# A conditioned layer norm and gated MLP on eight cores: the head reordered on every engine, and the first two chunks of the up projection taken by halves in four banks

## The chip, the cores and the metric

The kernel runs on all 8 NeuronCores of one Trainium2 chip. Each core computes 512 of the 4096 tokens; the cores exchange nothing. The metric is the device time of the slowest core in microseconds (us). A core has five engines with queues of their own: TensorE (PE), VectorE (DVE), ScalarE (ACT), GpSimd (POOL) and SyncE (SP), which here issues the loads and nearly all the stores. They meet only at semaphores.

## The reference

```python
# first layer: x (tokens, 512), cond (128)
out = (x - mean) * rsqrt(var + 1e-5) * weight + bias
x   = (out + tanh(cond @ lin_w.T + lin_b)) * weight + bias
# second layer
scale = cond @ norm_w.T + 1
h = x * (scale * rsqrt(mean(x * x) + 1e-6))
val, gate = split(h @ up_w.T)               # 2048 each
h = val * gelu(gate)
hq = act_quant(h)                           # 127 / max|h| of the token, rounded
wq = weight_quant(down_w)                   # -1, 0 or 1 times mean|w|
y  = hq @ wq.T + x
```

## The kernel before

A core holds its 512 tokens as four tiles of 128 tokens (`t` 0 to 3); tiles 0 and 1 are the first half, 2 and 3 the second. The up projection runs over 16 chunks `j`; a chunk has 128 columns of gate and 128 of val. To keep float32 accuracy with float16 products, weights and z are each split into a high and a low float16 part, and three partial products are added in PSUM (`parts`, L264: high by high, low weight by high z, high weight by low z). A gate or a val is thus 12 matmuls (3 parts by 4 slices `k` of the 512 inputs), of 256 columns for a half and of 512 for all tokens.

**The head** (until chunk 2's products) has four strands.

- x: `layer_stats` and `layer_mean` (L540 to L546, DVE) give mean and variance; `tile_rstd` (L495, POOL) the inverse root; `centre` and `first_layer` (L548, L554, DVE) write the first layer's result over x; `add_squares` (L395, ACT) sums squares; `tile_rms` and `normalise` (L499, L503, POOL) write z; `turn_z` (L254, PE) transposes it, 4 transposes a tile, into the two banks turn_ps; `z_hi` (L398, ACT) and `z_lo` (L561, DVE) write the two float16 parts of one half, four pieces each.
- The shift vector that `first_layer` adds: `add_lin_b` (L568, DVE) on four small products, a tanh on ACT (L441), `shift_vector`, `add_shift` (DVE), `spread_col` (L248, PE).
- The scale of z: products with norm_w (L337), `own_z_max`, a transpose (L343), `z_max`, `z_powers`, `z_scales` (DVE). `z_hi` waits for it.
- The weights of each chunk: `load_up` (SP), `sum_weights` (L406, ACT: sum of absolute values), `spread_wsum(g)` (L238, PE: a transpose that brings the sums of group g's chunks to every partition, in the bank wsum_ps), `weight_max` and `weight_scale` (L601, L607, DVE), `w_hi` (L414, ACT), `w_lo` (L624, DVE), and `weight_deq` (L616). Groups 0 to 3 are the chunks 0 to 3 one by one (`GROUPS`, L48).

All this is written out by hand as one order for each engine (PE L325 to L358, ACT L440 to L454, POOL L507 to L518, DVE L711 to L751, SP L213 to L221). An engine takes its instructions strictly in that order, and one that waits holds up all behind it. `keep_warm` (L320) puts products of no use, of 512 columns, between PE's others.

**The units.** `units` (L75) lists what PE takes from there on: chunks 0 and 1 for the first half, chunks 0 and 1 for the second half, chunks 2 to 11 for all tokens, then chunks 12 to 15 for each half. For unit u the gate goes to bank gate_ps[u % 2] and the val to val_ps[u % 2], ACT computes gelu (L463) and DVE `gated` (L630) multiplies. PE's gate of unit u waits until `gated(u-2)` is done (L362). Tables tell beside which unit the weights of later chunks are summed (`sum_beside`), scaled (`scale_beside`) and split (`split_beside`).

After the chunks come the token maxima (`grow_hmax`, DVE, and `turn_hmax`, L281, PE), the rounding of h, the down projection on PE (L315) and the output. The down weights are rounded on POOL from the middle of the kernel on.

## Time and profile before

| | us |
|---|---|
| median of 3 runs (130.24 to 131.03) | 130.77 |
| the profiled execution, its own time | 130.96 |
| its span on core 7, the slowest | 129.3 |
| spans of the eight cores | 127.4 to 129.3 |
| PE busy on core 7 | 113.4 |
| DVE, ACT, POOL busy | 95.4, 70.0, 34.1 |
| PE's first product of the up projection starts at | 20.42 |
| chunk 2's first product starts at | 34.33 |

All later numbers are of core 7. The profiled execution is 1.66 us longer than its span (what lies before the first and after the last instruction) and 0.19 us above the median of the runs.

### The profile page before, as it was taken

What the parts mean: (1) busy time and instruction counts of PE and PEld (TensorE: products, weight loads), DVE (VectorE), ACT (ScalarE), POOL (GpSimd) and SP (SyncE); (2) the same over time, 40 slices, a digit from 0 to 9 for tenths busy, and PEclk for the clock granted to TensorE, in tenths of its full rate; (3) what the DMA queues carried; (4) which work ended last, traced back from release to release, by engine and by line L of the source; (5) the groups of instructions that cost most, each with busy time, mean ns of one, the idle gap of its engine ahead of it and who ended that gap; (6) DMA issues with size and microseconds to landing.
All of it is one profiled execution on the core that took longest, in us unless ns stands there. A gap on an engine that the chain in (4) does not pass through costs nothing.

```text
span 129.3 us, 2370 instructions; the slowest of 8 cores (127.4 to 129.3 us)
## 1 busy us (share of the span) xinstructions
PE 113.4 (88%) x687; PEld 70.6 (55%) x687; DVE 95.4 (74%) x174; ACT 70.0 (54%) x119; POOL 34.1 (26%) x46
## 2 busy tenths in 40 slices
PE   0342999699999999999999999999997899999990
PEld 0332755498744454444544445448886698644560
DVE  1036996845784146673848999999999888999991
ACT  0007697777747789798585965253212015533910
POOL 2002688700000000000003714624699300000340
PEclk9999999999999999999999999999999999999998
DMA  3799994100689999988353200000000000000035
GB/s 74 134 302 316 313 310 127 51 8 0 172 191 265 288 295 316 291 293 198 132 162 92 77 3 0 0 0 5 0 0 0 0 5 3 0 0 0 0 134 195
DMA packets 5196, 15.36 MB, mean 119 GB/s; under 512 B 704, under 2 KB 960, under 8 KB 5184
## 3 DMA queue, kind: packets, MB, share of 16 engines
q1 hardware_dynamic: 5040, 15.08, 39.4%
q8 instruction: 6, 0.10, 0.3%
q10 hardware_dynamic: 144, 0.13, 0.3%
q14 instruction: 6, 0.05, 0.1%
HBM read 14.16 MB, written 1.05 MB: 118 GB/s over the span
## 4 chain that ended last, share of the span: by engine, by line
PE 69%; POOL 7%; DVE 6%; issue 5%; DMA 5%; ACT 3%; SPq 1%; DVEq 0%; POOLq 0%; ACTq 0%
PE val_ps L276 30%; PE gate_ps L276 29%; DMA x<-x 5%; PE turn_ps L315 4%; POOL z L505 3%; PE val_ps L315 2%; POOL rms L493 2%; POOL radicand L491 2%; DVE hmax_part L646 2%; PE wsum_ps L245 1%; DVE h L690 1%; DVE hmax L648 1%; ACT L441 1%; ACT h L430 1%; PE val_ps L251 1%
## 5 line engine op out<-in xcount | busy, mean ns | idle before, releaser
L276 PE MATMUL gate_ps<-zT,w_up 128*128 128x256 f16 (+1 forms) x264 | 46.0, 321 | 0.4
L276 PE MATMUL val_ps<-zT,w_up 128*128 128x256 f16 (+1 forms) x264 | 45.4, 321 | 0.0
L276 PEld LDWEIGHTS gate_ps<-zT,w_up 128*128 128x128 f16 x264 | 25.7, 98 | 17.4 <-issue 1.6
L276 PEld LDWEIGHTS val_ps<-zT,w_up 128*128 128x128 f16 x264 | 25.8, 98 | 14.4
L463 ACT ACTIVATE gelu<-gate_ps,w_deq 128x256 f32<-128x256 f32 (+1 forms) x22 | 12.5, 570 | 32.5 <-PE gate_ps L276 29.8
L627 DVE SCALAR_TENSOR_TENSOR w_up<-w_raw,wscale,w_up 128x1024 f16<-128x1024 f32 x16 | 21.3, 1334 | 6.1 <-ACT w_up L417 6.0
L529 POOL TENSOR_SCALAR down_raw<-down_raw,dmean 128x1024 f32<-128x1024 f32 x8 | 11.3, 1414 | 44.2 <-DVE dmean L655 44.2
L634 DVE SCALAR_TENSOR_TENSOR h<-val_ps,w_deq,gelu 128x256 f32<-128x256 f32 (+1 forms) x22 | 13.2, 600 | 8.0 <-PE val_ps L276 8.0
L417 ACT ACTIVATE w_up<-w_raw,wscale 128x1024 f16<-128x1024 f32 x16 | 18.1, 1137 | 0.9 <-DVE wscale L611 0.9
L411 ACT ACTIVATE w_up<-w_raw 128x1024 f16<-128x1024 f32 x16 | 16.7, 1047 | 0.7 <-DMA w_raw<-up 0.7
L523 POOL TENSOR_SCALAR w_down<-down_raw 128x1024 f16<-128x1024 f32 x8 | 8.7, 1095 | 13.2 <-DVE down_raw L661 13.2
L646 DVE TENSOR_REDUCE hmax_part<-h 128x512 f32<-128x1536 f32 (+1 forms) x5 | 9.7, 1930 | 0.2 <-DVE h L634 0.2
L423 ACT ACTIVATE w_down<-down_raw 128x1024 f16<-128x1024 f32 x8 | 8.3, 1043 | 0.0
L536 POOL TENSOR_TENSOR x<-z,x 128x512 f32<-128x512 f32 x2 | 2.5, 1270 | 19.3 <-ACT z L438 19.3
L315 PE MATMUL turn_ps<-w_down,q 128*128 128x512 f16 x32 | 7.4, 379 | 0.0
L441 ACT ACT_TABLE_LOAD x1 | 1.3, 1283 | 10.0 <-DVE cond_col L570 10.0
L315 PE MATMUL val_ps<-w_down,q 128*128 128x512 f16 (+1 forms) x32 | 6.5, 325 | 0.1
L430 ACT ACTIVATE h<-h 128x512 f32<-128x512 f32 x6 | 3.8, 625 | 5.3 <-DVE h L690 5.3
L330 PE MATMUL small_ps<-vec_col,w_down 128*128 128x1 f32 x8 | 1.8, 351 | 5.2 <-DVE cond_col L716 5.2
L661 DVE TENSOR_SCALAR down_raw<-down_raw 128x1024 f32<-128x1024 f32 x8 | 6.3, 792 | 0.0
L251 PE MATMUL val_ps<-ident,cond_col 128*128 128x128 f32 x8 | 2.2, 428 | 4.3 <-DVE cond_col L579 4.3
L690 DVE TENSOR_TENSOR h<-h,small_ps 128x512 f32<-128x512 f32 x8 | 5.3, 677 | 0.1
(90 smaller groups left out, 113.9 us busy)
## 6 DMA issues: line engine op xcount, KB each, us to landing
w_raw<-up SPq DMA_DIRECT2D x16, 512.0 KB, 7.6
down_raw<-down SPq DMA_DIRECT2D x8, 512.0 KB, 6.4
x<-x SPq DMA_DIRECT2D x4, 256.0 KB, 6.5
out<-x SPq DMA_DIRECT2D x3, 256.0 KB, 2.3
w_down<-lin_wt SPq DMA_DIRECT2D x1, 256.0 KB, 3.4
w_down<-norm_wt SPq DMA_DIRECT2D x1, 256.0 KB, 7.1
out<-x SPq DMA_DIRECT2D x1, 128.0 KB, 2.4
out<-x ACTq DMA_DIRECT2D x1, 128.0 KB, 2.1
```

The source lines that it names most:

```text
L276: mm = nc.tensor.matmul(bank[:, toks], w_up[:, j % UP_SLOTS, w_part, g, k, :], zT[:, z_part, k, toks], start=(n == 0 and k == 0), stop=(n ...
L315: mm = nc.tensor.matmul(y_ps[n][:, cols], q[:, j, t * P:(t + 1) * P], w_down[:, j, cols], start=(j == 0), stop=(j == J - 1))
L411: nc.scalar.activation(w_up[:, c % UP_SLOTS, 0].rearrange("p g k f -> p (g k f)"), w_raw[:, c % RAW_SLOTS, :], ACT.Abs, scale=2.0 / W_TOP, ...
L417: nc.scalar.activation(w_up[:, c % UP_SLOTS, 0].rearrange("p g k f -> p (g k f)"), w_raw[:, c % RAW_SLOTS, :], ACT.Copy, scale=wscale[:, c ...
L423: nc.scalar.activation(w_down[:, 2 * i:2 * i + 2, :], down_raw[:, 2 * i:2 * i + 2, :], ACT.Abs, accum_out=dsum[:, i:i + 1]).then_inc(dsum_ ...
L463: nc.scalar.activation(gelu[:, u % 2, toks], gate_ps[u % 2][:, toks], ACT.Gelu, scale=w_deq[:, j:j + 1]).then_inc(gelu_done, 1)
L523: nc.gpsimd.tensor_scalar(w_down[:, 2 * i:2 * i + 2, :], down_raw[:, 2 * i:2 * i + 2, :], 1.0, -ROUND, ALU.mult, ALU.add).then_inc(down_re ...
L529: nc.gpsimd.tensor_scalar(piece, piece, dmean[:, 2:3], ROUND, ALU.mult, ALU.add).then_inc(down_rounded, 1)
L627: nc.vector.scalar_tensor_tensor(lo, w_raw[:, c % RAW_SLOTS, :], wscale[:, c:c + 1], hi, ALU.mult, ALU.subtract).then_inc(w_lo_done, 1)
L634: nc.vector.scalar_tensor_tensor(h[:, j, toks], val_ps[u % 2][:, toks], w_deq[:, j:j + 1], gelu[:, u % 2, toks], ALU.mult, ALU.mult).then_ ...
L646: nc.vector.tensor_reduce(hmax_part[:, toks], run, AX.X, ALU.max, apply_absolute_value=True).then_inc(hmax_part_done, 1)
L690: nc.vector.tensor_tensor(group, group, qs_ps[hf][:, 0:HALF].rearrange("p (o t) -> p o t", o=1).to_broadcast([P, QG, HALF]), ALU.mult).the ...
```

## The change

On every engine the head is written in another order.

- SP: x's tiles 2 and 3 are loaded behind norm_w and chunk 0's weights. The loads of chunks 2 to 5, which followed at once, now wait: chunk 2's for `w_hi(0)`, chunk 3's for `z_hi(0)`, chunk 4's for all of chunk 0's gate (gate_ready 1), chunk 5's for all of chunk 1's gate (gate_ready 2).
- DVE: tile 0 goes through statistics, mean and `centre` before tile 1's statistics; `add_lin_b` no longer stands behind tile 1's; tile 3's `first_layer` stands before `w_lo(0)`; `weight_max(1)` stands behind `z_lo(0)`.
- ACT: a tanh of one column whose result nobody reads is put at the start, so that the table load stands there; `sum_weights` 0 and 1 come later, `sum_weights(2)` and `w_hi(2)` stand behind `z_hi(1)` and before the first gelu.
- PE: eight `keep_warm` products, now on zeros, at the very start. `spread_wsum(1)` moves from before `turn_z(0)` to behind all of chunk 0's products of the first half, `spread_wsum(2)` behind those of the second.
- POOL: `tile_rms(0)` and `normalise(0)` stand before `tile_rstd(2)`.
- Chunks 0 and 1 are one unit each for all tokens. Their products are still taken by halves, but gate and val of both keep a bank each (gate_ps0, val_ps0, gate_ps1, val_ps1) until both halves are in, and each partial product is taken for gate and val in turn (`early_products`). Their gelu and `gated` run once, on 512 columns. There are 20 units where there were 22.
- From chunk 2 on the gate of unit u waits for the gelu of unit u-2 and only the val for `gated(u-2)`.

```diff
-WARM = [3, 2, 3]
+WARM = [8, 2, 2, 3]
...
-    units = [(j, half) for half in halves for j in range(EARLY)]
-    units += [(j, both) for j in range(EARLY, J - LATE)]
+    units = [(j, both) for j in range(J - LATE)]
     units += [(j, half) for half in halves for j in range(J - LATE, J)]
...
-    split_beside = {c + 1: [c] for c in range(EARLY, 10)} | {11: [10, 11], 12: [12], 13: [13], 14: [14], 15: [15]}
-    sum_beside = {1: [4], 2: [5], 4: [6], 5: [7, 8], 6: [9], 7: [10], 8: [11], 9: [12], 10: [13, 14], 11: [15]}
+    split_beside = {c - 1: [c] for c in range(3, 10)} | {9: [10, 11], 10: [12], 11: [13], 12: [14], 13: [15]}
+    sum_beside = {0: [4], 1: [5], 2: [6], 3: [7, 8], 4: [9], 5: [10], 6: [11], 7: [12], 8: [13, 14], 9: [15]}
...
-            for t in range(T - 1):
-                load_x(t)
+            load_x(0)
+            load_x(1)
             sp.dma_start(norm_sb, norm_wt).then_inc(norm_loaded, 16)
             load_up(0)
-            load_x(T - 1)
-            for c in range(1, RAW_SLOTS):
-                load_up(c)
-            for u in range(3, J - 4):
+            load_x(2)
+            load_x(3)
+            load_up(1)
+            sp.wait_ge(w_hi_done, 1)
+            load_up(2)
+            sp.wait_ge(z_hi_done, K)
+            load_up(3)
+            sp.wait_ge(gate_ready, 1)
+            load_up(4)
+            sp.wait_ge(gate_ready, 2)
+            load_up(5)
+            for u in range(1, J - LATE - 2):
...
+            def early_products(j, n, hf):
+
+                wait_split(j, n)
+                last = n == len(parts) - 1 and hf == 1
+                gate_mm = product(j, 0, n, halves[hf], gate_ps[j])
+                if last:
+                    gate_mm.then_inc(gate_ready, 1)
+                if n == 0 and hf == 0:
+                    pe.wait_ge([centred, x1_ready][j], T)
+                val_mm = product(j, 1, n, halves[hf], val_ps[j])
+                if last:
+                    val_mm.then_inc(val_ready, 1)
...
-            spread_wsum(0)
-            pe.wait_ge(warm_ones_ready, 1)
-            keep_warm(WARM[0])
+            keep_warm(WARM[2])
             pe.wait_ge(zmax_own, 1)
             nc.tensor.transpose(zmax_row[:, 0:P], zs[:, 0:1].to_broadcast([P, P]), ident[:, :]).then_inc(zmax_spread, 1)
+            turn_z(0)
+            spread_wsum(0)
+            keep_warm(WARM[3])
+            turn_z(1)
+            for n in range(len(parts)):
+                early_products(0, n, 0)
             spread_wsum(1)
-            turn_z(0)
-            keep_warm(WARM[1])
-            turn_z(1)
-            spread_wsum(2)
-            keep_warm(WARM[2])
...
+            for n in range(len(parts)):
+                early_products(1, n, 0)
             for t in range(TH, T):
                 turn_z(t)
-
-            for u, (j, toks) in enumerate(units[1:], 1):
-                if u >= 2:
-                    pe.wait_ge(h_done, u - 1)
+            for j in range(EARLY):
+                for n in range(len(parts)):
+                    early_products(j, n, 1)
+                if j == 0:
+                    spread_wsum(2)
+
+            for u, (j, toks) in enumerate(units):
+                if u < EARLY:
+                    continue
+                pe.wait_ge(gelu_done, u - 1)
                 up_products(u, 0, gate_ps[u % 2], gate_ready)
...
+            act.wait_ge(warm_zeros_ready, 1)
+            nc.scalar.activation(table_col[:, :], warm_zeros[:, 0:1], ACT.Tanh)
             act.wait_ge(shift_step, 1)
             nc.scalar.activation(cond_col[:, 3, :], cond_col[:, 2, :], ACT.Tanh).then_inc(tanh_done, 1)
-            sum_weights(0)
             add_squares(0)
             add_squares(1)
...
-            sum_weights(1)
+            sum_weights(0)
+            add_squares(2)
             w_hi(0)
-            sum_weights(2)
-            add_squares(2)
             z_hi(0)
             add_squares(3)
+            sum_weights(1)
             w_hi(1)
+            z_hi(1)
+            sum_weights(2)
+            w_hi(2)
             sum_weights(3)
...
             layer_stats(0)
-            layer_stats(1)
+            layer_mean(0)
             add_lin_b()
-            layer_stats(2)
             shift_vector()
-            layer_mean(0)
-            layer_mean(1)
-            layer_mean(2)
             add_shift()
             centre(0)
+            layer_stats(1)
+            layer_mean(1)
+            first_layer(0)
             centre(1)
-            first_layer(0)
             first_layer(1)
+            layer_stats(2)
+            layer_mean(2)
+            own_z_max()
+            centre(2)
+            z_max()
+            z_powers()
+            first_layer(2)
+            weight_max(0)
+            weight_scale(0)
+            z_scales()
             layer_stats(3)
...
             w_lo(0)
-            first_layer(3)
             z_lo(0)
             weight_deq(0)
+            weight_max(1)
+            weight_scale(1)
             w_lo(1)
+            weight_deq(1)
+            z_lo(1)
             weight_max(2)
-            weight_deq(1)
+            weight_scale(2)
+            weight_deq(2)
+            w_lo(2)
```

PE's order around the sums of chunk 1's weights. Before, after the transpose that spreads the scale of z (L343), the row L245 is `spread_wsum(1)`:

```order
L343 MATMUL small_ps<-ident,zs 128x128 [waits zmax_own]
L245 MATMUL wsum_ps<-ident,wsum 128x128 [waits wsum_ready,wmax_ready]
L261 MATMUL turn_ps0<-ident,z 128x128 [waits z_ready]
L261 MATMUL turn_ps0<-ident,z 128x128
L261 MATMUL turn_ps1<-ident,z 128x128 x2
L323 MATMUL gate_ps1<-warm_ones 128x512 x2
L261 MATMUL turn_ps0<-ident,z 128x128 [waits z_ready]
```

Now; the first two rows are the third partial product of chunk 0's gate, and wsum_ps is `spread_wsum(1)`:

```order
L280 MATMUL gate_ps0<-zT,w_up 128x256 [waits w_hi_done,z_lo_done]
L280 MATMUL gate_ps0<-zT,w_up 128x256 [waits z_lo_done] x3
L280 MATMUL val_ps0<-zT,w_up 128x256 x4
L253 MATMUL wsum_ps<-ident,wsum 128x128 [waits wsum_ready,wmax_ready]
L280 MATMUL gate_ps1<-zT,w_up 128x256 [waits w_hi_done,z_hi_done]
L280 MATMUL gate_ps1<-zT,w_up 128x256 [waits z_hi_done] x3
L280 MATMUL val_ps1<-zT,w_up 128x256 [waits x1_ready]
L280 MATMUL val_ps1<-zT,w_up 128x256 x3
```

The spread of chunk 1's sums stood ahead of every product, and now stands behind the eight that wait for z_lo and right before chunk 1's own first product, which waits for w_hi.

ACT's order from chunk 1's `w_hi` on, before (L417 is `w_hi(1)`, L403 `z_hi(1)`):

```order
L417 ACTIVATE w_up<-w_raw,wscale 128x1024 [waits wscale_ready,wsum_ready]
L411 ACTIVATE w_up,wsum<-w_raw 128x1024 [waits raw_loaded3]
L463 ACTIVATE gelu<-gate_ps0,w_deq 128x256 [waits gate_ready,w_deq_ready]
L403 ACTIVATE zT<-turn_ps0,zs 128x256 [waits turned,z_scale_ready]
L403 ACTIVATE zT<-turn_ps0,zs 128x256
L403 ACTIVATE zT<-turn_ps1,zs 128x256 x2
L463 ACTIVATE gelu<-gate_ps1,w_deq 128x256 [waits gate_ready,w_deq_ready]
L411 ACTIVATE w_up,wsum<-w_raw 128x1024 [waits raw_loaded4]
```

Now, from `sum_weights(1)` (the first row) on; the two L448 rows are `w_hi` of chunks 1 and 2:

```order
L442 ACTIVATE w_up,wsum<-w_raw 128x1024 [waits raw_loaded1]
L448 ACTIVATE w_up<-w_raw,wscale 128x1024 [waits wscale_ready,wsum_ready]
L434 ACTIVATE zT<-turn_ps0,zs 128x256 [waits turned,z_scale_ready]
L434 ACTIVATE zT<-turn_ps0,zs 128x256
L434 ACTIVATE zT<-turn_ps1,zs 128x256 x2
L442 ACTIVATE w_up,wsum<-w_raw 128x1024 [waits raw_loaded2]
L448 ACTIVATE w_up<-w_raw,wscale 128x1024 [waits wscale_ready,wsum_ready]
L442 ACTIVATE w_up,wsum<-w_raw 128x1024 [waits raw_loaded3]
L498 ACTIVATE gelu<-gate_ps0,w_deq 128x512 [waits gate_ready,w_deq_ready]
L442 ACTIVATE w_up,wsum<-w_raw 128x1024 [waits raw_loaded4]
L498 ACTIVATE gelu<-gate_ps1,w_deq 128x512 [waits gate_ready,w_deq_ready]
```

`z_hi(1)` now stands right behind `w_hi(1)`; `sum_weights(2)`, `w_hi(2)` and `sum_weights(3)` stand between it and the first gelu, which before came ahead of `z_hi(1)`. `w_hi(3)`, not shown, follows behind the sums of chunk 5.

SP's order at the start, before, from x's first tiles on:

```order
L202 DMA x1<-x 128x512 x3
L217 DMA w_down<-norm_wt 128x512
L207 DMA w_raw<-up 128x1024
L202 DMA x1<-x 128x512
L207 DMA w_raw<-up 128x1024 x5
L207 DMA w_raw<-up 128x1024 [waits w_lo_done]
L210 DMA down_raw<-down 128x1024 [waits h_done]
```

Now:

```order
L202 DMA x1<-x 128x512 x2
L217 DMA w_down<-norm_wt 128x512
L207 DMA w_raw<-up 128x1024
L202 DMA x1<-x 128x512 x2
L207 DMA w_raw<-up 128x1024
L207 DMA w_raw<-up 128x1024 [waits w_hi_done]
L207 DMA w_raw<-up 128x1024 [waits z_hi_done]
L207 DMA w_raw<-up 128x1024 [waits gate_ready] x2
L207 DMA w_raw<-up 128x1024 [waits w_lo_done]
L210 DMA down_raw<-down 128x1024 [waits h_done]
```

Five loads of w_raw that had no wait are now one without, and four behind waits on ACT and PE.

## Rows read from the trace of the kernel before

**Rows 1.** The page: span, and busy time of each engine.

```profile
span 129.3 us, 2370 instructions; the slowest of 8 cores (127.4 to 129.3 us)
...
PE 113.4 (88%) x687; PEld 70.6 (55%) x687; DVE 95.4 (74%) x174; ACT 70.0 (54%) x119; POOL 34.1 (26%) x46
```

**Rows 2.** The chain that ended last: start us, us, what.

```profile
9.96 1.28 ACT L441
...
15.20 0.20 POOL radicand L491
...
16.27 0.69 POOL z L505
...
18.87 1.30 POOL radicand L491
...
23.88 1.78 POOL z L505
...
26.53 1.31 PE gate_ps L276 x12
```

**Rows 3.** PE's timeline: start us, us, operation, count, idle time before, releaser.

```profile
14.98 1.49 PE L323 MATMUL gate_ps<-warm_ones 128*128 128x512 f16 x3
...
17.05 0.45 PE L245 MATMUL wsum_ps<-ident,wsum 128*128 128x128 f32 x1
...
19.59 0.81 PE L323 MATMUL gate_ps<-warm_ones 128*128 128x512 f16 x3
20.42 1.82 PE L276 MATMUL gate_ps<-zT,w_up 128*128 128x256 f16 x8
...
25.90 0.63 PE L261 MATMUL turn_ps<-ident,z 128*128 128x128 f32 x4 [1.19 <-POOL z L505]
26.36 1.47 PE L276 MATMUL gate_ps<-zT,w_up 128*128 128x256 f16 x12
...
34.33 2.75 PE L276 MATMUL gate_ps<-zT,w_up 128*128 128x512 f16 x12
...
100.83 0.41 PE L286 MATMUL turn_ps<-ident,hmax 128*128 128x128 f32 x2 [1.29 <-DVE hmax L648]
```

**Rows 4.** DVE's timeline in the head.

```profile
6.99 0.69 DVE L542 BATCH_NORM_STATS2 stats<-x 128x6 f32<-128x512 f32 x1 [2.01 <-DMA x<-x]
...
9.74 0.14 DVE L570 TENSOR_TENSOR cond_col<-small_ps,vec_col 128x4 f32<-128x4 f32 x1
...
12.16 1.41 DVE L551 SCALAR_TENSOR_TENSOR x<-x,mean_var,val_ps 128x512 f32<-128x512 f32 x2
13.48 1.40 DVE L558 SCALAR_TENSOR_TENSOR x<-x,rstd,val_ps 128x512 f32<-128x512 f32 x2
...
18.25 0.28 DVE L605 TENSOR_REDUCE wmax<-wsum_ps 128x1 f32<-128x129 f32 x1
...
18.72 0.14 DVE L611 TENSOR_SCALAR wscale<-wmax 128x1 int32<-128x1 int32 x1
...
18.84 1.27 DVE L627 SCALAR_TENSOR_TENSOR w_up<-w_raw,wscale,w_up 128x1024 f16<-128x1024 f32 x1
...
21.77 1.65 DVE L564 SCALAR_TENSOR_TENSOR zT<-turn_ps,zs,zT 128x256 f16<-128x256 f32 x4
```

**Rows 5.** ACT's timeline.

```profile
12.13 1.06 ACT L411 ACTIVATE w_up<-w_raw 128x1024 f16<-128x1024 f32 x1 [0.67 <-DMA w_raw<-up]
...
16.70 1.14 ACT L417 ACTIVATE w_up<-w_raw,wscale 128x1024 f16<-128x1024 f32 x1
...
19.80 1.57 ACT L403 ACTIVATE zT<-turn_ps,zs 128x256 f16<-128x256 f32 x4 [0.31 <-PE turn_ps L261]
...
37.29 0.69 ACT L463 ACTIVATE gelu<-gate_ps,w_deq 128x512 f32<-128x512 f32 x1 [2.39 <-PE gate_ps L276]
```

**Rows 6.** Loads of a chunk's weights: one alone (15 to 21 us), all sixteen's median.

```profile
w_raw<-up SPq DMA_DIRECT2D x1, 512.0 KB, 4.3
...
w_raw<-up SPq DMA_DIRECT2D x16, 512.0 KB, 7.6
```

More of the change, by code:

```diff
@@ L264, in _, with product @@
             parts = [(0, 0), (1, 0), (0, 1)]
-            def up_products(u, g, bank, done, some=range(len(parts))):
-                j, toks = units[u]
-                for n in some:
-                    w_part, z_part = parts[n]
-                    if g == 0 and j not in [c for c, _ in units[:u]]:
-                        pe.wait_ge([w_hi_done, w_lo_done][w_part], j + 1)
-                    for k in range(K):
-                        if g == 0 and u in (0, EARLY) and n != 1:
-                            pe.wait_ge([z_hi_done, z_lo_done][z_part], K * (toks.stop // HALF - 1) + k + 1)
-                        mm = nc.tensor.matmul(bank[:, toks], w_up[:, j % UP_SLOTS, w_part, g, k, :], zT[:, z_part, k, toks],
-                                              start=(n == 0 and k == 0), stop=(n == len(parts) - 1 and k == K - 1))
-                if some[-1] == len(parts) - 1:
-                    mm.then_inc(done, 1)
+            def product(j, g, n, toks, bank):
+                w_part, z_part = parts[n]
+                for k in range(K):
+                    if j < EARLY and g == 0:
+                        pe.wait_ge([z_hi_done, z_lo_done][z_part], K * (toks.stop // HALF - 1) + k + 1)
+                    mm = nc.tensor.matmul(bank[:, toks], w_up[:, j % UP_SLOTS, w_part, g, k, :], zT[:, z_part, k, toks],
+                                          start=(n == 0 and k == 0), stop=(n == len(parts) - 1 and k == K - 1))
+                return mm
@@ L281, in turn_hmax, with up_products @@
+            def up_products(u, g, bank, done):
+                j, toks = units[u]
+                for n in range(len(parts)):
+                    if g == 0 and toks.start == 0:
+                        wait_split(j, n)
+                    mm = product(j, g, n, toks, bank)
+                mm.then_inc(done, 1)
             def turn_hmax(hf):
@@ L322, in keep_warm @@
                 for i in range(n):
-                    nc.tensor.matmul(gate_ps[1][:, :], warm_ones[:, 0:P], warm_ones[:, :], start=True, stop=True)
+                    nc.tensor.matmul(gate_ps[1][:, :], warm_zeros[:, 0:P], warm_zeros[:, :], start=True, stop=True)
+            pe.wait_ge(warm_zeros_ready, 1)
+            keep_warm(WARM[0])
             pe.wait_ge(ones_ready, 1)
@@ L466, in _ @@
                     sum_weights(c)
-                if u == 0:
-                    z_hi(1)
                 for i in down_sum_beside.get(u, []):
```

70 lines of the change are left out of this document (29 added, 41 removed).

## The prediction

> **What bounds the kernel now.** I read the page first: PE is busy 113.4 of 129.3 us and the next engine, DVE, 95.4 [rows 1]. Then the chain that ended last: up to 26 us it runs over DVE, ACT and POOL, from 26.53 on over PE's products, with one stop near the end, where PE idles 1.29 us for DVE's hmax before it takes the token maxima at 100.83 [rows 2, 3]. So the time is the moment at which PE runs without gaps, plus the products still to do then. From chunk 2 on the change leaves every table as it was, chunk by chunk. I therefore compare one moment: the start of chunk 2's first product, 34.33 now [rows 3]. What lies behind it (95.0 us of span, 1.66 around it) I carry over.
>
> Up to there PE needs 96 products of 256 columns, at 1.31 us for 12 [rows 2], 0.109 each: 10.5 us, the same in both orders. The first product starts at 20.42, chunk 2 at 34.33 [rows 3], so 13.9 - 10.5 = 3.4 us are pacing by z_hi, transposes, spreads and 1.19 us of waiting for tile 3's z. That wait has a cause of its own: POOL took 1.30 us for a radicand at 18.87 and 1.78 for tile 3's z at 23.88 [rows 2], against 0.20 and 0.69 for others of the kind; the first began 0.03 us behind a `w_lo` on DVE (18.84, 1.27 us long, [rows 4]), the second beside the next `w_lo`.
>
> **The first product comes earlier.** x's tile 0 has the same two loads ahead of it, so DVE starts its statistics at 6.99 again [rows 4]. `add_lin_b` started at 9.74 behind tile 1's statistics and now follows tile 0's: 6.99 + 0.69, a small mean, about 7.9. The table load of 1.28 us stood between it and the shift [rows 2]; it now runs at the start of ACT, which is idle there, and costs nothing. Tanh and two small DVE steps end near 8.7, where `centre(0)` starts; it started at 12.16 [rows 4].
>
> From there on DVE is the bound: four centres, four first layers and three statistics at 0.66 or a little less each (two take 1.41 and 1.40, the second ends 0.66 after the first, [rows 4]) are 7.2 us; ten small steps (means, maxima, powers, scales, 0.06 to 0.37 us each) with their hand-offs 2.4; waits for the scale of z, its transpose and tile 3's rstd 0.9. So `w_lo(0)` starts at 19.2. It was 18.84, but tile 3's first layer is now done before it, not after. The new order of loads asks for tile 2 at 12.4. It now stands behind the same bytes as chunk 0's weights did, and those had landed when ACT took them at 12.13 [rows 5]: just in time. The waits for chunks 2 and 3 cost nothing: a lone load takes 4.3 us [rows 6], so they are in by 24, and are asked for at 31.
>
> On ACT `w_hi(0)` runs from 16.4 to 17.5, and `z_hi(0)` follows tile 1's transposes at 17.85. Its first piece takes a quarter of 1.57 and some [rows 5], so PE's first product starts at 18.5: 1.9 us earlier than 20.42.
>
> **What the new order then waits for.** The sum, in us from the start of the span:
>
> 1. `z_lo(0)` stands behind `w_lo(0)`: 19.2 + 1.2 + 1.65 [rows 4] = 22.05. The third partial product of chunk 0 waits for it. Its last five products and the spread behind them end at 23.05.
> 2. Only then can the sums of chunk 1 be used, since `spread_wsum(1)` stands behind those products: maximum 0.28, scale 0.14 [rows 4], each with 0.1 of hand-off, then `w_hi(1)`, 1.14 [rows 5]: 24.9, PE at 25.0. PE has waited 2.1 us; queued behind its wait are all products, the transposes of tiles 2 and 3, and through them ACT and DVE.
> 3. Eight products to 25.9; `w_lo(1)` starts at 25.0 and takes 1.27, so the next begins at 26.4 (0.5 wait); 16 products to 28.15.
> 4. Tiles 2 and 3 are turned behind them: 8 transposes at 0.46 for four (26.36 - 25.90, [rows 3]) to 29.05. Nothing covers what follows: `z_hi(1)` starts at 29.4, PE at 30.0 (0.95 wait), and the first four products come at its pace of 0.375, to 31.25 (0.8 lost). Before, chunk 1's first halves lay over this.
> 5. 20 products to 33.4, the spread of chunk 2's sums, 24 products to 36.15.
> 6. Chunk 2's gate needs the bank gate_ps0, so gelu(0). ACT takes it behind `w_hi(2)`, which waits for that spread (33.7 plus maximum and scale: 34.4), and `sum_weights(3)`, 1.06 [rows 5], of which 0.1 laps over: 36.5, and 0.69 for the gelu itself [rows 5]: 37.15. PE starts chunk 2 at 37.3 (1.15 wait).
> 7. One step behind it: chunk 5's load waits for all of chunk 1's gate (issue at 36.0, landing 40.3 by [rows 6]), its sum and `w_hi(3)` stand in one row, and `w_lo(3)` ends at 43.9, 0.15 after PE asks.
>
> 37.3 - 34.33 + 0.15 = 3.1 us late. The rest costs nothing: the eight products at the start, 0.43 each at the slow rate of [rows 3] (1.49 for three, less the last one's tail), end at 5.4 while vec and lin still land; halved gelus and `gated` lay beside PE. The collisions on POOL leave the path: `normalise(2)` may meet `w_lo(0)` again, but even 1.1 us late tile 3's z is there at 23.3, and is turned at 28.15. The profiled execution gives 130.96 + 3.1 = 134.1; it lies 0.19 over the median, so 133.9.
>
> The Trainium skill (SBUF — State Buffer, section SBUF: two separate sides) says that GpSimd and a DVE instruction with two SBUF inputs shut each other out for the whole instruction. The trace agrees: 1.30 and 1.78 us in place of 0.20 and 0.69 [rows 2]. By that rule the change takes 2.2 us off the path; it is in the terms above already, as the z of tile 3 that nobody waits for.
>
> **Bounds of what the trace does not show.** The hand-offs of steps 1 to 7 are some twenty; in this head they take 0.05 to 0.25 each. At 0.03 less everywhere chunk 2 starts 0.8 earlier, at 0.05 more 1.4 later. PE's late stop before 100.83 (1.3 us) may vanish or double, since it hangs on how DVE and POOL meet: -1.3 to +1.3. I take zero for both.
>
> **The rivals.**
>
> *PE at half rate in chunk 0's first halves.* PE's rate shows in the rows: three useless products took 1.49 us at 14.98 and 0.81 at 19.59 [rows 3], the level of 1.2 and of 2.4 GHz, after some 5 us of work with small gaps (the granted clock reads 1.00 in both). Now it idles for most of 11 to 18.5. If the 24 products then take 0.213 each, the second eight end at 22.3 and the third at 24.0, the spread at 24.4 instead of 23.05, and all behind it is 1.4 later: 135.3. For it: the idle time. Against it: eight useless products at the very start and four more between. The Trainium skill (TensorE: Matmul & The Clock Gate, section HAM oscillation — how this bites in real kernels) has the array fall back to half rate after idle stretches between bursts; by that rule this rival's time holds.
>
> *Chunks 4 and 5 land late.* They are asked for only at 33.2 and 36.0. With the 7.6 us of a load in company [rows 6] in place of 4.3, chunk 5 lands 3.3 later, and `w_hi(3)`, `w_lo(3)` and PE with it: 137.1. Against it: two loads in flight there, not five.
>
> *The early start is passed on whole.* The other side. If PE loses between its first product and chunk 2 no more than the 3.4 us of before, chunk 2 starts at 18.5 + 13.9 = 32.4: 130.77 - 1.9 = 128.9. It decides at one point: whether the scale of chunk 1 is written before PE runs out of chunk 0 (22.9). For it: that weight sum is ready at 21. Against it: PE's own row puts its spread behind those products.
>
> *Half of it.* Waits 2 and 6 come out as half: 133.9 - 1.6 = 132.3, or with the stop at 100.83 gone as well, 131.0.
>
> **How the numbers follow.** The sum as it stands 0.50; half rate 0.18; late loads 0.08; half of the waits 0.15; early start whole 0.09. Forecast 133.9. The low end is half of the waits with the late stop gone, 131.0; the high end half rate with hand-offs 1.4 longer, 136.7; outside lie the early start and the worst of the late loads. A measurement here tells about 1% (1.3 us) from no change. Faster by over that needs the early start: 0.09. Within it (129.5 to 132.1): the better part of "half": 0.12. Slower: 0.79.
>
> **What would show it.** Right: first product near 18.5; PE idle some 2 us before `spread_wsum(1)` has led to `w_hi(1)` (near 23 to 25), 1 us before `z_hi(1)` (29 to 30) and 1 us for gelu(0) (36 to 37.3); chunk 2 at 37.3; no PE wait for POOL's z. Wrong: chunk 2 before 34.3, or chunk 1's first product before 23.5; the half rate shows as 0.2 us a product from 18.5 on, late loads as ACT waiting for w_raw around 38 to 41.

## The result: 7.1% slower

The changed kernel takes 139.9 us (median of 4 runs, 139.64 to 140.10), the kernel before 130.55 on the same chip (130.24 to 131.03): ratio 1.0712, 95% interval 1.0668 to 1.0755. Forecast were 133.9 us, in a range up to 136.7. The direction was right, the size three times too small. Some executions of these kernels ran over 1.5% longer than the kernel's fastest, mostly with one die slower (up to 148.7 us for the kernel before); the ratios here and below leave those out, the medians do not, so a ratio can be lower than its median suggests.

The profiled execution took 139.73 us. Its page, on core 5, has no engine with much more to do than before [rows 1] except PE, which is busy 8.3 us longer with 7 instructions more:

```profile
span 137.8 us, 2431 instructions; the slowest of 8 cores (134.0 to 137.8 us)
...
PE 121.7 (88%) x694; PEld 72.7 (53%) x694; DVE 96.3 (70%) x172; ACT 69.7 (51%) x118; POOL 32.8 (24%) x46
...
PEclk9975555777999999999999999999999999999999
```

PE's timeline after, core 5 (start us, us, operation, count, idle time before, releaser), to be held against [rows 3]. Useless products are those that write gate_ps from warm_zeros:

```profile
6.21 0.63 PE L259 MATMUL val_ps<-ident,cond_col 128*128 128x128 f32 x4
9.38 1.09 PE L259 MATMUL val_ps<-ident,cond_col 128*128 128x128 f32 x4 [2.54 <-DVE cond_col L612]
...
15.87 1.49 PE L351 MATMUL gate_ps<-warm_zeros 128*128 128x512 f16 x3
17.38 1.08 PE L269 MATMUL turn_ps<-ident,z 128*128 128x128 f32 x4
19.32 1.46 PE L280 MATMUL gate_ps<-zT,w_up 128*128 128x256 f16 x4 [0.86 <-ACT zT L434]
20.58 1.06 PE L280 MATMUL val_ps<-zT,w_up 128*128 128x256 f16 x4
22.00 1.01 PE L280 MATMUL gate_ps<-zT,w_up 128*128 128x256 f16 x4 [0.36 <-DVE w_up L660]
...
25.36 0.42 PE L253 MATMUL wsum_ps<-ident,wsum 128*128 128x128 f32 x1
27.99 0.82 PE L280 MATMUL gate_ps<-zT,w_up 128*128 128x256 f16 x4 [2.21 <-ACT w_up L448]
28.66 0.60 PE L280 MATMUL val_ps<-zT,w_up 128*128 128x256 f16 x4
29.38 1.01 PE L280 MATMUL gate_ps<-zT,w_up 128*128 128x256 f16 x4
...
31.88 1.06 PE L280 MATMUL val_ps<-zT,w_up 128*128 128x256 f16 x4
32.73 1.09 PE L269 MATMUL turn_ps<-ident,z 128*128 128x128 f32 x8
34.59 1.36 PE L280 MATMUL gate_ps<-zT,w_up 128*128 128x256 f16 x4 [0.77 <-ACT zT L434]
35.80 0.60 PE L280 MATMUL val_ps<-zT,w_up 128*128 128x256 f16 x4
...
42.07 2.75 PE L280 MATMUL gate_ps<-zT,w_up 128*128 128x512 f16 x12 [1.20 <-ACT gelu L498]
...
48.03 1.02 PE L280 MATMUL gate_ps<-zT,w_up 128*128 128x512 f16 x4 [0.29 <-ACT w_up L448]
49.42 1.89 PE L280 MATMUL gate_ps<-zT,w_up 128*128 128x512 f16 x8 [0.36 <-DVE w_up L660]
...
109.65 0.41 PE L314 MATMUL turn_ps<-ident,hmax 128*128 128x128 f32 x2 [1.30 <-DVE hmax L681]
...
118.37 1.47 PE L280 MATMUL val_ps<-zT,w_up 128*128 128x256 f16 x12
```

Four things are to be seen. The waits stand where the prediction put them: 2.21 us for `w_hi(1)`, 0.77 for `z_hi(1)`, 1.20 for gelu(0). Chunk 2 starts at 42.07 instead of 34.33, 7.74 us later. The stop for hmax near the end is the same (1.30, before 1.29). And four products of 256 columns take 0.60 us from 35.80 on, but 1.01 to 1.06 in most rows from 20.58 to 31.88: PE runs at half rate (1.2 GHz) through all of chunk 0's first halves and most of chunk 1's. It was at the full one at 6.21 (four transposes in 0.63), then idled for 2.54 us, and was at half from 9.38 (1.09). One row departs from this: the products right behind the wait of 2.21 us are at the full rate (0.60 at 28.66), and the half one is back from 29.38 on, in the middle of products without a gap. The fall does not stand right behind the wait on this core. The granted clock by stretch says the same (columns: stretch, its length, PE busy, granted clock, DMA share, GB/s):

```profile
core 5: us, PE busy (x), PEclk, DMA share, GB/s
...
8.00:19.30 11.30, 8.20 (x29) 0.54 0.38 131
19.30:28.00 8.70, 6.11 (x26) 0.61 0.49 121
28.00:34.60 6.60, 5.68 (x33) 0.74 0.01 2
34.60:42.10 7.50, 6.01 (x50) 1.00 0.27 72
```

DVE's row, the one that answers to [rows 4]: its statistics of tile 0 start at 7.34 (6.99 before), `w_lo(0)` at 20.46, and `z_lo(0)` ends at 23.31.

```profile
7.34 0.69 DVE L575 BATCH_NORM_STATS2 stats<-x 128x6 f32<-128x512 f32 x1 [2.57 <-DMA x<-x]
...
20.46 1.28 DVE L660 SCALAR_TENSOR_TENSOR w_up<-w_raw,wscale,w_up 128x1024 f16<-128x1024 f32 x1
21.66 1.65 DVE L597 SCALAR_TENSOR_TENSOR zT<-turn_ps,zs,zT 128x256 f16<-128x256 f32 x4
```

On ACT (the answer to [rows 5]), the sum of chunk 5's weights waits for its load, which was asked for late; that is where the 0.29 and 0.36 at 48 to 49.4 come from:

```profile
26.59 1.15 ACT L448 ACTIVATE w_up<-w_raw,wscale 128x1024 f16<-128x1024 f32 x1 [4.19 <-DVE wscale L644]
...
45.70 1.06 ACT L442 ACTIVATE w_up<-w_raw 128x1024 f16<-128x1024 f32 x1 [2.27 <-DMA w_raw<-up]
```

The loads themselves were quick, a median of 5.9 us in place of 7.6 [rows 6]. POOL's `z` of tile 2 met `w_lo(0)` again (20.71, 1.60 us long against 0.69 for others), and nobody waited for it.

The same program on core 3 of the same execution has the same waits up to chunk 2, starts its first product 0.36 us earlier and chunk 2 2.10 us earlier. What differs in between is the rate, and the place where it was lost a second time:

```profile
21.63 1.01 PE L280 MATMUL gate_ps<-zT,w_up 128*128 128x256 f16 x4 [0.36 <-DVE w_up L660]
22.44 0.85 PE L280 MATMUL val_ps<-zT,w_up 128*128 128x256 f16 x4
23.13 0.60 PE L280 MATMUL gate_ps<-zT,w_up 128*128 128x256 f16 x4
...
26.48 1.01 PE L280 MATMUL gate_ps<-zT,w_up 128*128 128x256 f16 x4 [2.21 <-ACT w_up L448]
...
29.81 0.60 PE L280 MATMUL gate_ps<-zT,w_up 128*128 128x256 f16 x4
...
39.97 2.75 PE L280 MATMUL gate_ps<-zT,w_up 128*128 128x512 f16 x12 [1.20 <-ACT gelu L498]
...
45.48 2.75 PE L280 MATMUL gate_ps<-zT,w_up 128*128 128x512 f16 x12
...
105.89 0.41 PE L314 MATMUL turn_ps<-ident,hmax 128*128 128x128 f32 x2 [0.61 <-DVE hmax L681]
```

Here PE reached the full rate near 22.9, idled 2.21 us for `w_hi(1)`, and came back at half. From its first product, at 18.96, to chunk 2 core 3 took 39.97 - 18.96 = 21.01 us, core 5 42.07 - 19.32 = 22.75; the eight cores lie between 21.00 and 22.75. Core 3 ends 3.8 us earlier than core 5 (134.0 against 137.8), and the rate is not all of it: behind chunk 2 core 3 has no wait in chunk 3's gate (45.48), where core 5 loses 0.98 us to a late load, and its stop for hmax is 0.61 us in place of 1.30. The slowest core is the one on which both come together.

### The profile page after: what moved, and what is told of

It is laid out like the page before. It is cut to its first block, busy times and chain, and to the rows that moved or that the text cites. A ratio compares the mean times of both kernels' runs of the same rounds, so it can differ in the third digit from the quotient of the medians.

```text
span 137.8 us, 2431 instructions; the slowest of 8 cores (134.0 to 137.8 us)
## 1 busy us (share of the span) xinstructions
PE 121.7 (88%) x694; PEld 72.7 (53%) x694; DVE 96.3 (70%) x172; ACT 69.7 (51%) x118; POOL 32.8 (24%) x46
## 4 chain that ended last, share of the span: by engine, by line
PE 65%; DVE 11%; DMA 8%; issue 8%; ACT 6%; SPq 1%; DVEq 0%; ACTq 0%
PE val_ps L280 28%; PE gate_ps L280 28%; DMA x<-x 4%; DMA w_raw<-up 4%; PE turn_ps L343 3%; ACT w_up L448 2%; DVE w_up L660 2%; PE val_ps L343 2%; DVE stats L575 2%; ACT zT L434 1%; DVE hmax_part L679 1%; DVE x L584 1%; PE wsum_ps L253 1%; DVE h L723 1%; DVE hmax L681 1%
## 5 line engine op out<-in xcount | busy, mean ns | idle before, releaser
L280 PE MATMUL gate_ps<-zT,w_up 128*128 128x256 f16 (+1 forms) x264 | 49.9, 331 | 6.5 <-ACT w_up L448 2.5
L280 PE MATMUL val_ps<-zT,w_up 128*128 128x256 f16 (+1 forms) x264 | 48.8, 332 | 0.0
L280 PEld LDWEIGHTS gate_ps<-zT,w_up 128*128 128x128 f16 x264 | 26.2, 100 | 26.3 <-issue 10.8
L280 PEld LDWEIGHTS val_ps<-zT,w_up 128*128 128x128 f16 x264 | 26.7, 102 | 15.4
L498 ACT ACTIVATE gelu<-gate_ps,w_deq 128x512 f32<-128x512 f32 (+1 forms) x20 | 11.9, 596 | 25.6 <-PE gate_ps L280 24.0
L448 ACT ACTIVATE w_up<-w_raw,wscale 128x1024 f16<-128x1024 f32 x16 | 18.1, 1139 | 8.1 <-DVE wscale L644 8.1
L667 DVE SCALAR_TENSOR_TENSOR h<-val_ps,w_deq,gelu 128x512 f32<-128x512 f32 (+1 forms) x20 | 12.8, 638 | 2.2 <-ACT gelu L498 1.3
L351 PE MATMUL gate_ps<-warm_zeros 128*128 128x512 f16 x15 | 7.1, 626 | 1.9 <-DVE warm_zeros L744 1.9
L343 PE MATMUL turn_ps<-w_down,q 128*128 128x512 f16 x32 | 7.4, 379 | 0.0
L597 DVE SCALAR_TENSOR_TENSOR zT<-turn_ps,zs,zT 128x256 f16<-128x256 f32 x8 | 3.3, 477 | 5.7 <-ACT zT L434 5.7
L569 POOL TENSOR_TENSOR x<-z,x 128x512 f32<-128x512 f32 x2 | 2.5, 1272 | 19.3 <-ACT z L469 19.3
L638 DVE TENSOR_REDUCE wmax<-wsum_ps 128x1 f32<-128x129 f32 (+2 forms) x9 | 3.5, 391 | 4.9 <-PE wsum_ps L253 4.9
L343 PE MATMUL val_ps<-w_down,q 128*128 128x512 f16 (+1 forms) x32 | 6.5, 325 | 0.2 <-ACT q L463 0.2
L434 ACT ACTIVATE zT<-turn_ps,zs 128x256 f16<-128x256 f32 x8 | 3.1, 470 | 6.2 <-PE turn_ps L269 6.2
```

The source lines that it names most:

```text
L280: mm = nc.tensor.matmul(bank[:, toks], w_up[:, j % UP_SLOTS, w_part, g, k, :], zT[:, z_part, k, toks], start=(n == 0 and k == 0), stop=(n ...
L343: mm = nc.tensor.matmul(y_ps[n][:, cols], q[:, j, t * P:(t + 1) * P], w_down[:, j, cols], start=(j == 0), stop=(j == J - 1))
L351: nc.tensor.matmul(gate_ps[1][:, :], warm_zeros[:, 0:P], warm_zeros[:, :], start=True, stop=True)
L448: nc.scalar.activation(w_up[:, c % UP_SLOTS, 0].rearrange("p g k f -> p (g k f)"), w_raw[:, c % RAW_SLOTS, :], ACT.Copy, scale=wscale[:, c ...
L498: nc.scalar.activation(gelu[:, u % 2, toks], gate_ps[u % 2][:, toks], ACT.Gelu, scale=w_deq[:, j:j + 1]).then_inc(gelu_done, 1)
L667: nc.vector.scalar_tensor_tensor(h[:, j, toks], val_ps[u % 2][:, toks], w_deq[:, j:j + 1], gelu[:, u % 2, toks], ALU.mult, ALU.mult).then_ ...
```

## The experiments

The theory after this reading: (a) four orders inside the change cost PE's waits (the spread of chunk 1's sums behind chunk 0, tiles 2 and 3 turned behind chunk 1, `sum_weights(3)` ahead of gelu(0), loads 2 to 5 asked for late), and (b) those waits and the idle head hold PE at half rate, which costs about 3 us more on the slowest core. The rival: the rate follows from something else, or matters little, and the orders explain all. Times are medians; ratios are to the kernel before, on the same chip.

| run | time, us | ratio (95%) |
|---|---|---|
| a_warm | 137.62 | 1.0548 (1.0475 to 1.0620) |
| a_warm2 | 139.52 | 1.0585 (1.0511 to 1.0660) |
| a_turns | 135.54 | 1.0379 (1.0301 to 1.0458) |
| a_spread | 136.64 | 1.0461 (1.0381 to 1.0540) |
| a_loads | 137.94 | 1.0569 (1.0503 to 1.0635) |
| a_gelu | 140.94 | 1.0717 (1.0645 to 1.0789) |
| a_mix | 132.48 | 1.0148 (1.0103 to 1.0194) |
| a_mixw | 131.41 | 1.0063 (1.0036 to 1.0090) |
| a_best1 | 130.80 | 1.0039 (1.0021 to 1.0057) |
| b_table | 130.56 | 0.9968 (0.9930 to 1.0006) |
| b_cold | 131.14 | 1.0067 (1.0043 to 1.0092) |
| b_best | 130.45 | 1.0000 (0.9982 to 1.0019) |

**a_warm: PE kept busy.** The changed kernel with more useless products in PE's gaps.

```diff
             spread_col(w_sq_ps, cond_col[:, 1, :], w_sq_spread)
+            keep_warm(9)
...
-            keep_warm(WARM[2])
+            keep_warm(10)
...
-            keep_warm(WARM[3])
+            keep_warm(7)
             turn_z(1)
+            keep_warm(4)
...
             spread_wsum(1)
+            keep_warm(7)
```

> The changed kernel with useless products put into PE's idle stretches of the head: 9 behind the first spread, 10 in place of 2 before the transpose of z's scale, 7 in place of 3 between tiles 0 and 1, 4 before the first product, 7 before chunk 1's first product. Nothing else moves. Half-rate theory: PE keeps the full rate from 5 us on (products 0.109 apart from the first one), chunk 2 starts near 37.5 instead of 42.1, time 135.4 (between 134.5 and 136.5). Order theory (hand-offs and waits alone make the loss): chunk 2 at 41 to 42, time 139.5 or more, since the fillers can only delay what stands behind them.

On the slowest core (7) the first nine ran at half rate and delayed the spread of shift, so that the first product came 2.0 us later than on core 5 of the changed kernel. From it on all ran at the full rate, and chunk 2 started 40.91 - 21.29 = 19.62 us behind it, against 22.75:

```profile
21.29 1.36 PE L280 MATMUL gate_ps<-zT,w_up 128*128 128x256 f16 x4 [0.41 <-ACT zT L437]
22.52 0.60 PE L280 MATMUL val_ps<-zT,w_up 128*128 128x256 f16 x4
...
40.91 2.75 PE L280 MATMUL gate_ps<-zT,w_up 128*128 128x512 f16 x12 [1.20 <-ACT gelu L501]
```

So between first product and chunk 2 the half rate is worth 3.1 us on the slowest core, and the fillers themselves took back most of that by their delay. Over the cores it is worth 1.4 to 3.1: seven of the eight take 19.62 to 19.73 us here, against 21.00 to 22.75 in the changed kernel. The eighth, core 4, takes 21.04; there the rate fell at 21.98, behind a wait of 0.86 us for `w_lo(0)` that the others have too. The time is 1.6 points under the change's (2.1 us), between what the two theories expected.

**a_warm2: fewer of them** (3, 5, 4, 3, and 5 in the gap before chunk 1).

> The changed kernel with products of zeros in TensorE's gaps, and nothing else: 3 after w_sq's spread (about 7 us), 5 ahead of the spread of z's maximum, 4 and 3 around the turn of tile 1, and 5 in the gap in which chunk 1 waits for w_hi(1). In the earlier run with more of them the first nine stood in front of shift's spread and made VectorE wait 3.0 us for it; here only 3 do. If TensorE's rate is a main part of the miss, products run at full rate from before the first one on, the first product starts within 0.5 us of the changed kernel's 19.32, chunk 2 starts 19 to 20 us behind it (22.75 in the changed kernel, 19.6 with the ten and more fillers), at 38.5 to 39.7, and the time is 136.0 to 137.3 us. If what the other run showed was the effect of a shifted head and not of the rate, the time stays within 1 us of the changed kernel's 139.9.

The head is not delayed much (first product 19.98 on core 6, 19.17 on core 1). Chunk 2 starts 39.61 - 19.98 = 19.63 us behind it on core 6, as with the many fillers. On core 1 the rate fell back near 22, behind 0.86 us of waiting for `w_lo(0)`, and it is 21.04. What is won at chunk 2 the late loads partly take: on core 6 the spread behind chunk 2 waits 1.25 us for chunk 5's sum. The ratio, 1.0585, is 1.3 points better than the change's; by it the time is some 138.0 us, 0.7 over the range expected and 1.9 under the changed kernel's, so it fits neither theory to the number, though core 6's chunk 2 lies in the range that the half-rate theory gave (38.5 to 39.7). The profiled execution was a longer one, 140.38 us, and its rows show a further cost: behind the waits that follow chunk 2 on core 6 (1.25, 0.53 and 0.36 us) eight products of 512 columns took 3.41 us, which take 1.89 on core 5 of the changed kernel. The rate fell there too.

**Each order alone.** a_turns, a_spread, a_loads and a_gelu:

```diff
             spread_wsum(1)
-            for n in range(len(parts)):
-                early_products(1, n, 0)
             for t in range(TH, T):
                 turn_z(t)
+            for n in range(len(parts)):
+                early_products(1, n, 0)
```

> The changed kernel with the transposes of tiles 2 and 3 ahead of chunk 1's first halves on PE, so that z_hi(1) lies beside these products as it did before the change. Order theory (step 4 of the sum): the wait of 0.8 for z_hi(1), its pacing of 0.8 and the transposes' 0.9 go, chunk 2 starts 2.3 earlier, time 137.6. Half-rate theory alone: no change from 139.9, since as many products run at half rate.

```diff
             for n in range(len(parts)):
+                if n == 2:
+                    spread_wsum(1)
                 early_products(0, n, 0)
-            spread_wsum(1)
```

> The changed kernel with the spread of chunk 1's sums one partial product earlier, between chunk 0's second and third. Order theory (steps 1 and 2 of the sum): w_hi(1) starts 1.7 us earlier (24.9 instead of 26.6), chunk 1's first product too, time 138.3. Rival (w_hi(1) is held by its weight sum or by ACT's own row): w_hi(1) stays at 26.6, time 139.9.

```diff
-            sp.wait_ge(w_hi_done, 1)
-            load_up(2)
...
-            sp.wait_ge(gate_ready, 2)
-            load_up(5)
+            for c in range(2, RAW_SLOTS):
+                load_up(c)
```

> The changed kernel with the loads of chunks 2 to 5 issued at once, as before the change. Loads theory: ACT's wait of 2.27 us for chunk 5's weights and PE's two waits of 0.65 in all behind it go, time 139.2. Rival (the loads were held back for a reason): tiles 2 and 3 of x land later, DVE waits for them and the time is 139.9 or more.

```diff
             w_hi(2)
-            sum_weights(3)
...
+                if u == 0:
+                    sum_weights(3)
```

> The changed kernel with sum_weights(3) behind the first gelu on ACT instead of before it. Order theory (step 6 of the sum): gelu(0) and chunk 2's first product come 1.04 earlier. Two ways on from there: all of it reaches the end, time 138.5; or the late load of chunk 5 takes it back, since ACT waits for that load (2.27 us in the changed kernel) longer by as much, time 139.5.

Turning the tiles earlier gave 3.3 points (4.3 us), where the order alone should have given 2.3 us and the rate alone nothing: the wait for `w_hi(1)` shrank to 1.32, that for `z_hi(1)` to 0.28, and the full rate stood from the turns on (eight in 1.09 us) and outlasted the wait. Chunk 2 starts at 37.44:

```profile
25.04 1.09 PE L269 MATMUL turn_ps<-ident,z 128*128 128x128 f32 x8
```

The earlier spread gave 2.5 points (3.3 us, expected 1.6): wait 0.50 in place of 2.21, full rate from 27.68 on, chunk 2 at 38.73. So in both runs the full rate came back to stay earlier than in the changed kernel (32.7), and the gain is larger than that of the order alone:

```profile
26.03 1.01 PE L280 MATMUL gate_ps<-zT,w_up 128*128 128x256 f16 x4 [0.50 <-ACT w_up L449]
```

The early loads gave 1.4 points (1.9 us, expected 0.7); the rows show 0.97 us of it (from 42.07 to chunk 3's second half 9.07 us, now 49.70 - 41.60 = 8.10), and the rest lies within the intervals of the ratios. The gelu gave nothing, the second of the two ways expected: PE's wait for it is gone (0.16 in place of 1.20), and the load of chunk 5, whose request waits for chunk 1's gate and so comes no earlier, takes it back as 1.19, 0.53 and 0.36 us of waits (core 5 of the changed kernel: 0.29 and 0.36). Behind them the rate fell on this core, the slowest of a longer execution of 141.80 us, as in a_warm2; core 3, with 0.61, 0.53 and 0.37, kept it. A gain before a late load is a gain for nothing:

```profile
40.86 2.75 PE L280 MATMUL gate_ps<-zT,w_up 128*128 128x512 f16 x12 [0.16 <-issue]
...
47.51 0.40 PE L253 MATMUL wsum_ps<-ident,wsum 128*128 128x128 f32 x2 [1.19 <-ACT w_up L442]
...
49.82 3.45 PE L280 MATMUL gate_ps<-zT,w_up 128*128 128x512 f16 x8 [0.36 <-DVE w_up L661]
```

**a_mix, a_mixw, a_best1: all four together**, then with fillers (5, 5, 4, 3), then with fillers 3, 5, 4, 3 and two more swaps, on DVE and ACT:

```diff
             centre(3)
-            first_layer(3)
             w_lo(0)
+            first_layer(3)
...
-            add_squares(3)
             sum_weights(1)
+            add_squares(3)
```

> The changed kernel with four of its orders taken back or mended at once: the spread of chunk 1's sums one partial product earlier, tiles 2 and 3 turned before chunk 1's first halves, sum_weights(3) behind the first gelu, loads of chunks 2 to 5 at once. PE's useless products as in the changed kernel. If the single gains (2.8, 3.9, 1.5 and that of the gelu) added up it would be 131 or less; by stepping the rows through with PE at half rate up to 30 us, chunk 2 starts at 36.1 and the time is 133.5; if the half rate were not there, chunk 2 at 32.5 and 130.

> As a_mix, with more useless products in PE's idle stretches, fewer than in a_warm so that they fit in even at half rate: 5 behind the first spread, 5 in place of 2 before the transpose of z's scale, 4 in place of 3, 3 before the first product. Half-rate theory: products 0.109 apart from the first on, chunk 2 at 33, time 130.5, some 3 us under a_mix. Rival (the fillers delay the head by as much as the rate gives back, as in a_warm): the same as a_mix within 1 us.

> The changed kernel with all its mends: spread_wsum(1) one part earlier, tiles 2 and 3 turned ahead of chunk 1, sums behind the gelus, loads 2 to 5 issued at once, fillers 3, 5, 4, 3 (two less in front of shift's spread than in the version that gave 131.41 us), w_lo(0) ahead of first_layer(3) on VectorE and sum_weights(1) ahead of the squares of tile 3 on ScalarE. If the head of the change is limited by such hand-offs alone, the first product starts at 19.0, the waits for w_lo(0) (0.86) and w_hi(1) (0.40) go, chunk 2 starts at 33.3 to 34.0 and the time is 129.8 to 130.8. If VectorE's work itself is the limit (everything that is moved forward moves something else back), chunk 2 stays at 34.3 to 35.0 and the time at 131.0 to 132.0; z_lo of the first halves would then be late, since first_layer(3) and with it tile 3 is later by w_lo's 1.3 us.

The four take away 5.6 of the 7.1 points. The two orders that PE waits for most sum to 5.8 alone; each shortens PE's idling, so that the rate too comes back earlier, and that can be had only once. The rows stepped through with half rate up to 30 had given chunk 2 at 36.1 and 133.5; it is 35.06 on core 1, where the rate was back at 23.7, and 132.48:

```profile
23.72 0.61 PE L274 MATMUL gate_ps<-zT,w_up 128*128 128x256 f16 x4
```

The fillers bring another 0.9 points, 1.1 us, where the half-rate theory expected 3 and its rival under 1: with them PE is at the full rate from 10.9 on, but the first product comes 0.38 us later, and without them only chunk 0's first two partial products were slow. From first product to chunk 2 it is 15.03 us in place of 15.89. So the 3 us of half rate belong to the order with the waits; with most of the waits gone it is worth 0.9. The last version starts its first product at 19.50 and chunk 2 at 34.09:

```profile
19.50 1.36 PE L274 MATMUL gate_ps<-zT,w_up 128*128 128x256 f16 x4 [0.84 <-ACT zT L431]
...
34.09 2.75 PE L274 MATMUL gate_ps<-zT,w_up 128*128 128x512 f16 x12 [0.16 <-issue]
```

The waits for `w_lo(0)` and `w_hi(1)` are gone, as expected. Yet with its first product 0.9 us earlier than before (20.42, [rows 3]) chunk 2 is only 0.24 earlier, and the time is 0.4% longer, 130.80, at the top edge of what I expected if such hand-offs were all. It beats the change by 6.7 points and not the kernel before.

**b_table: the table load alone**, put into the kernel before.

```diff
+            act.wait_ge(warm_ones_ready, 1)
+            nc.scalar.activation(table_col[:, :], warm_ones[:, 0:1], ACT.Tanh)
             act.wait_ge(shift_step, 1)
```

> The kernel before with one part of the change alone: a tanh of one column at ACT's start, so that the table load of 1.28 us leaves the path from add_lin_b to the shift. If the head is bound by that path: first product 0.6 to 1.2 earlier, time 129.5 to 129.9 against 130.5. Rival (POOL's chain and its meetings with w_lo bound it): no change that can be measured.

Shift's spread comes 1.2 us earlier (11.08), and the first product at 20.39, as before: ACT stands at `sum_weights(0)` until its load lands at 12.86, ahead of the squares, and PE's turn of tile 3 still waits 1.10 us for POOL's z. The time is 0.3% lower, an interval that holds no change. Chunk 2 starts at 33.92, 0.4 earlier than in [rows 3]. Where two chains end together, shortening one gives little.

**b_cold: the kernel before without fillers.**

```diff
-WARM = [3, 2, 3]
+WARM = [0, 0, 0]
```

> The kernel before without its eight useless products. Theory that they hold up the rate in that order: without them TensorE stays at half rate beyond chunk 0's first halves, as in the changed kernel, and each half of chunk at that rate costs about 2.6 us more than at the full one: 132.5 to 136. Rival: chunk 0's first halves run at half rate in this order anyway, with fillers in front of them or without, and the dense products behind them bring the full rate back: within 0.7 us of 130.6.

It runs at half rate to 25.7, all of chunk 0's first halves, and loses 0.7% (0.4 to 0.9), where the theory expected 132.5 us or more. The rival held:

```profile
20.22 2.32 PE L276 MATMUL gate_ps<-zT,w_up 128*128 128x256 f16 x8 [0.56 <-ACT zT L403]
22.33 1.91 PE L276 MATMUL val_ps<-zT,w_up 128*128 128x256 f16 x8
24.04 1.06 PE L276 MATMUL gate_ps<-zT,w_up 128*128 128x256 f16 x4
...
25.75 1.18 PE L261 MATMUL turn_ps<-ident,z 128*128 128x128 f32 x8
26.77 1.47 PE L276 MATMUL gate_ps<-zT,w_up 128*128 128x256 f16 x12
```

The slow products fill the time in which PE waited for tile 3's z in any case (1.19 us, [rows 3]), no gap follows, and the full rate is there from the turns on. The order of before forgives half rate, since the z that PE waits for is made meanwhile; the changed one pays for it, since its waits of 2.21 and 0.77 us begin only when PE has done the slow products ahead of them (2.21 both on core 3 and on core 5, from 24.27 and from 25.78).

**b_best: the kernel before, with the table load and three moves.**

```diff
-            sum_weights(0)
             add_squares(0)
+            sum_weights(0)
...
+            tile_rstd(3, 5)
+            tile_rms(1, 6)
             normalise(1)
-            tile_rstd(3, 6)
...
             layer_stats(3)
+            layer_mean(3)
```

> The kernel before with the table preload of the change and three moves: add_squares(0) ahead of sum_weights(0) on ScalarE, layer_mean(3) directly behind layer_stats(3) on VectorE, and tile_rstd(3) ahead of tile_rms(1) on GpSimd, so that rstd of tile 3 no longer stands behind z of tile 1, where w_lo(0) on VectorE stretches it (1.29 instead of 0.19 us). If the chain over tiles bounds the head, z(1) ends 0.6 us earlier, first_layer(3) no longer waits 0.98 us for rstd, tile 3 is turned 1.0 to 1.5 us earlier than at 25.48, chunk 2 starts 0.5 to 1.2 us earlier than at 33.92, and the time is 129.3 to 130.1. If TensorE at half rate bounds it, or the work of the other engines only shifts, it is within 0.5 us of 130.56.

The radicand of tile 3 is back at 0.19 us, but its z still meets `w_lo(1)`, which starts at 22.98 on DVE:

```profile
23.06 1.76 POOL L508 TENSOR_SCALAR z<-x,rms 128x512 f32<-128x512 f32 x1 [0.18 <-POOL rms L496]
```

Chunk 2 starts at 33.51 on the slowest core, 0.4 earlier than in b_table; the time is that of the kernel before (1.0000), as the second of the two expectations had it. The collision moved, it did not go.

## Why the prediction was wrong

The sum by its own steps, on core 5; forecast against measured:

| step | forecast, us | measured, us | late by |
|---|---|---|---|
| DVE's row: `z_lo(0)` ends | 22.05 | 23.31 | 1.26 |
| 1: from there to the end of the spread behind chunk 0 | 1.00 | 2.47 (to 25.78) | 1.47 |
| 2: to chunk 1's first product | 1.95 | 2.21 (27.99) | 0.26 |
| 3: 24 products of chunk 1, to the turns | 3.15 | 4.74 (32.73) | 1.59 |
| 4: turns, `z_hi(1)`, its pacing | 3.10 | 3.07 (35.80) | 0.0 |
| 5: 44 products and a spread | 4.90 | 4.91 (40.71) | 0.0 |
| 6: gelu(0) | 1.15 | 1.36 (42.07) | 0.2 |
| 7: what is lost behind chunk 2 | 0.15 | 1.08 | 0.93 |

They sum to 5.7 us; 3.1 + 5.7 = 8.8, which is 139.73 - 130.96. (The last row is the move of the last products of the up projection, 118.37 - 109.55 = 8.82, less the 7.74 of chunk 2.) Before, on core 7:

```profile
109.55 1.47 PE L276 MATMUL val_ps<-zT,w_up 128*128 128x256 f16 x12
```

**The step that failed is the rate, a rival that I priced at 1.4 us and gave 0.18.** Steps 1 and 3 are late by some 3.0 us together, and a_warm puts the whole at 3.1 on the slowest core. The working took the eight fillers at the start as a reason against it. They did bring the full rate on core 5 (6.21), but it was gone again after 2.54 us of waiting for the shift; on four of the eight cores the first four transposes still took 1.09 us. And the rival was confined to "chunk 0's first halves"; behind them it had the full rate. In fact the 2.1 us wait that I had worked out as step 2 can itself take the rate: on core 3 one already regained was gone behind it, and on core 5 it was full for some eight products behind it and then fell. I priced waits and rate apart where one leads to the other.

By the Trainium skill (TensorE: Matmul & The Clock Gate, section HAM oscillation — how this bites in real kernels) the array falls back to half rate after idle stretches between bursts. The trace agrees on core 3, behind an idle stretch of 1.88 us, from 9.02 on (four transposes in 0.83, then two fillers in 1.06), and behind the one of 2.21 us. The idle stretches of this order called for more than the 0.18.

**DVE's row was mis-sized by 1.26 us.** Tile 0 landed 0.35 later, `centre(0)` began at 9.26 in place of 8.7 in all, and between it and `w_lo(0)` lay 11.2 us, not 10.5: an issue gap of 0.48, 0.36 for tile 3's rstd. The first product came at 19.32, not 18.5. `w_hi(0)` stood behind tile 2's squares until 17.68; I had it at 16.4. No run changes this row alone, so its 1.26 us are read from the rows and not shown by an experiment.

**The late loads were mis-sized by 0.9.** The mechanism of step 7 is right (ACT waits for w_raw at 45.70, 2.27 us), the rival that makes it 3.3 was too dear, 0.15 too cheap. a_loads took 0.97 us of it back in the rows, and 1.4 points in the time.

**Right:** the waits of steps 2, 4 and 6 in place and within 0.3 us in size; steps 4 and 5; the table load off the path (b_table shows that this alone is worth nothing that can be measured in the kernel before); POOL's collision without a price; on core 5 nothing more than 0.1 us lost from chunk 3's second half on; and that the early start would not be passed on. The 0.5 us of waiting for `w_lo(1)` in step 3 did not come at half rate; at the full one, in a_warm, it is 0.20. The stop for hmax, taken as unchanged, was so on core 5 (1.30), but only 0.61 on core 3.

Two readings in the working were off without deciding anything: behind the eight fillers there are seven more and not four (two, two and three), and twenty hand-offs at 0.05 more each are 1.0 us and not 1.4, so that the high end of the range, 136.7, had 0.4 us to spare by its own terms. It took half rate once and hand-offs once, not the DVE row, the loads and twice the rate together.

**Left open.** No run fills PE's wait ahead of chunk 1 alone, so what that wait by itself does to the rate is argued from the rows, not shown. Nor is what decides on which core the rate falls: a wait of 0.86 us came before a fall on one core of a_warm and not on the seven others. Why the best mended version, with a first product 0.9 us earlier, is still not faster than before isn't shown by a run; its profile has 14.6 us from first product to chunk 2 against 13.9. Why b_best's 0.4 us at chunk 2 does not show in its time is open too; the ten executions that its ratio rests on differ by 0.8 us.
